# A two-layer attention and expert kernel on one core: the routed tiles in two parts, two rows to a partition

## What was changed

The 32 groups are dealt to the experts in two halves. Each half has its own region of `slot_rows`, its own counts and tables, and its own `ydram`; each rounds the experts' rows up to tiles of 256, so there are 2 x 72 tiles. The tables of the first half are made in the turn before the last, its pads are issued at the start of the last turn, and the expert weights are split into their high and low parts within the last turn. The second half's tables are made between tiles 4 to 23 of the first half, and its pads go out beside tiles 16 to 23. While the second half's tiles run, from its fifth tile on, the results of the first half are gathered (two indirect DMAs a tile) and combined (one group every four tiles). The second half's groups are combined at the end, as all were before. A tile's row load becomes one indirect DMA that brings two neighbouring rows to each partition, and the store of a tile writes two neighbouring rows from each partition. The base rows come into other buffers, since the tiles use the old ones. The spare rows behind each half's region are filled with zeros, twice as many as before.

```diff
+COMBINE_AT, COMBINE_EVERY = 4, 4
+PAD_AT = 16
+TABLE_TILES = 2 + E
+CAP = 64 * P + TILE
+
+
+HALVES = 2
+REGION = E * CAP + E * TILE
...
+    half_groups = groups // HALVES
+    half_tiles = 2 * (seqs // HALVES) * P // TILE + E
+    tiles = HALVES * half_tiles
...
+        pair_rows = slot_rows.rearrange("(n h) d -> n (h d)", h=2)
...
-        yg = ydram.rearrange("(i h p) d -> i p h d", h=2, p=P)
-        c_base = [xa, xb]
+        yg = [y_.rearrange("(i p h) d -> i p h d", h=2, p=P) for y_ in ydram]
+        c_base = [x_in, ctx_in]
         c_y = [KF[p_].bitcast(F32).rearrange("p (n d) -> p n d", d=D) for p_ in range(2)]
...
+            with loop(1, min(1 + half_groups, groups - 2)) as i:
+                run_turn(i, l0=True, l1=True, pre=True, f1=True, half=0)
+            if 1 + half_groups < groups - 2:
+                with loop(1 + half_groups, groups - 2) as i:
+                    run_turn(i, l0=True, l1=True, pre=True, f1=True, half=1)
...
+            for h in range(HALVES):
+                spare = slot_rows[h * REGION + E * CAP:(h + 1) * REGION, :]
+                sp.dma_start(spare.rearrange("(n p) d -> p n d", p=P),
+                             zeros[:, :].bitcast(I32).unsqueeze(1).to_broadcast([P, 2 * E, D])).then_inc(spare_filled, 16)
...
+            with sp.Fori(0, half_tiles // 4) as iq:
+                for par in range(4):
+                    sp.wait_ge(r_out.sem, r_out.at(iq * 4 + par, 0))
+                    sp.dma_start(yg[0][iq * 4 + par], r_y[par % 2]).then_inc(r_stored[par % 2].sem, 16)
+
+            for i in range(half_tiles, tiles):
+                g, part = divmod(i - half_tiles - COMBINE_AT, COMBINE_EVERY)
+                if part == 0 and 0 <= g < half_groups:
+                    if g:
+                        store_out(g - 1)
+                    if g == 0:
+                        sp.wait_ge(base_stored.sem, base_stored.before(groups + 1))
+                    load_base(g)
+                store_tile(i)
+            store_out(half_groups - 1)
+            for i in range(half_groups, groups):
+                load_base(i)
+                if i > half_groups:
+                    store_out(i - 1)
+            store_out(groups - 1)
...
+            def pad(h, n):
+
+                e, k = divmod(n, 2)
+                pool.indirect_dma_start(slot_rows[:, :], bass.IndirectOffsetOnAxis(pad_i[:, h, k, e:e + 1], 0),
+                                        zeros[:, :].bitcast(I32), None).then_inc(padded[h], 16)
...
+                    if f1 and not l1 and p < 2 * E:
+                        if p == 0:
+                            pool.wait_ge(tables_made[0], 1)
+                        pad(0, p)
...
-            pool.wait_ge(tables_made, 1)
-            for e in range(E):
-                for h_ in range(2):
-                    pool.indirect_dma_start(slot_rows[:, :], bass.IndirectOffsetOnAxis(pad_i[:, h_, e:e + 1], 0),
-                                            zeros[:, :].bitcast(I32), None).then_inc(padded, 16)
-            pool.wait_ge(scattered.sem, scattered.before(groups))
-            pool.wait_ge(padded, 16 * 2 * E)
-            pool.wait_ge(spare_filled, 16)
-            for i in range(tiles):
+            def load_rows(i):
                 if i >= 2:
                     pool.wait_ge(r_turned.sem, r_turned.at(i - 2, 0))
-                for h_ in range(2):
-                    pool.indirect_dma_start(r_in[i % 2][:, h_, :].bitcast(I32), None, slot_rows[:, :],
-                                            bass.IndirectOffsetOnAxis(ridx[:, h_, i:i + 1], 0))\
-                        .then_inc(r_loaded[i % 2].by(h_), 16)
-
-            pool.wait_ge(tables_made, 2)
+                pool.indirect_dma_start(r_in[i % 2].rearrange("p h d -> p (h d)").bitcast(I32), None, pair_rows,
+                                        bass.IndirectOffsetOnAxis(ridx[:, i:i + 1], 0))\
+                    .then_inc(r_loaded[i % 2].by(0), 16)
+
+            def load_results(i, c):
+                if i >= 2 and c == 0:
+                    pool.wait_ge(combined.sem, combined.at(i - 2, 0))
+                n = i * 2 * SEQS + c
+                pool.indirect_dma_start(c_y[i % 2][:, c, :], None, ydram[i // half_groups][:, :],
+                                        bass.IndirectOffsetOnAxis(yidx[:, n:n + 1], 0))\
+                    .then_inc(y_loaded[i % 2].by(c), 16)
+
+            pool.wait_ge(scattered.sem, scattered.before(groups))
+            pool.wait_ge(padded[0], 16 * 2 * E)
+            pool.wait_ge(spare_filled, 16 * HALVES)
+            for i in range(half_tiles):
+                load_rows(i)
+                if i == PAD_AT:
+                    pool.wait_ge(tables_made[1], 1)
+                if PAD_AT <= i < PAD_AT + E:
+                    pad(1, 2 * (i - PAD_AT))
+                    pad(1, 2 * (i - PAD_AT) + 1)
+            pool.wait_ge(padded[1], 16 * 2 * E)
+            per_tile = 2 * SEQS // COMBINE_EVERY
+            for i in range(half_tiles, tiles):
+                load_rows(i)
+                g, part = divmod(i - half_tiles - COMBINE_AT, COMBINE_EVERY)
+                if 0 <= g < half_groups:
+                    if g == 0 and part == 0:
+                        pool.wait_ge(tables_made[0], 2)
+                        for p_ in range(2):
+                            pool.wait_ge(r_stored[p_].sem, r_stored[p_].before(half_tiles // 2))
+                    for c in range(part * per_tile, (part + 1) * per_tile):
+                        load_results(g, c)
+            pool.wait_ge(tables_made[1], 2)
...
+            def experts_high(c):
+                act.wait_ge(w_loaded[2 + c // 2], 2 * 16)
+                act.activation(EW[0][:, c * (EXPERTS // 2):(c + 1) * (EXPERTS // 2)], experts_in[c], ACT.Copy, scale=S_W)\
+                    .then_inc(w_high, 1)
...
+                    if not l1 and f1 and p in (19, 21, 23, 25):
+                        experts_high((p - 19) // 2)
...
+                    if l1 and not l0:
+
+                        if p == 1:
+                            count_rows(0, tail.link)
+                        if p == 2:
+                            sum_tiles(tail.link)
+                        if 3 <= p < 3 + E:
+                            tile_rows(0, p - 3, tail.link)
+                        if 17 <= p < 17 + E:
+                            result_rows(0, p - 17, tail.link)
+                    if f1 and not l1 and p in (19, 21, 23, 25):
+                        experts_low((p - 19) // 2)
...
+            def combine(i, k):
+                par, ih = i % 2, i // 2
+                if k == 0:
+                    dve.wait_ge(b_loaded[par].sem, b_loaded[par].at(ih, "base"))
+                    dve.wait_ge(y_loaded[par].sem, y_loaded[par].at(ih, 2 * SEQS - 1))
+                else:
+                    dve.wait_ge(combined_first.sem, combined_first.at(i, 0))
+                for s in range(SEQS):
+                    c = k * SEQS + s
+                    n = i * 2 * SEQS + c
+                    ins = dve.scalar_tensor_tensor(out=c_base[par][:, s, :], in0=c_y[par][:, c, :],
+                                                   scalar=gate_of[:, n:n + 1], in1=c_base[par][:, s, :],
+                                                   op0=ALU.mult, op1=ALU.add)
+                ins.then_inc((combined if k else combined_first).by(0), 1)
+
+            def two_tiles(ih):
                 rows_low(ih * 2, 0)
                 hidden_low(ih * 2 - 1, 1)
                 expert_out(ih * 2 - 2, ih - 1, 0)
                 rows_low(ih * 2 + 1, 1)
                 hidden_low(ih * 2, 0)
                 expert_out(ih * 2 - 1, ih - 1, 1)
+
+
+            for ih in range(2, 2 + TABLE_TILES):
+                two_tiles(ih)
+                if ih == 2:
+                    dve.wait_ge(dispatched.sem, dispatched.at(groups - 1, 0))
+                    count_rows(1, link)
+                if ih == 3:
+                    sum_tiles(link)
+                if 4 <= ih < 4 + E // 2:
+                    for e in range(2):
+                        tile_rows(1, 2 * (ih - 4) + e, link)
+                if 4 + E // 2 <= ih < 4 + E:
+                    for e in range(2):
+                        result_rows(1, 2 * (ih - 4 - E // 2) + e, link)
+            if 2 + TABLE_TILES < half_tiles // 2:
+                with dve.Fori(2 + TABLE_TILES, half_tiles // 2) as ih:
+                    two_tiles(ih)
+            for ih in range(half_tiles // 2, tiles // 2):
+                two_tiles(ih)
+
+                g, part = divmod(2 * ih - half_tiles - COMBINE_AT, COMBINE_EVERY)
+                if part == COMBINE_EVERY - 2 and 0 <= g < half_groups:
+                    combine(g, 0)
+                    combine(g, 1)
             hidden_low(tiles - 1, 1)
             expert_out(tiles - 2, tiles // 2 - 1, 0)
             expert_out(tiles - 1, tiles // 2 - 1, 1)
-
-            for i in range(groups):
-                par, ih = i % 2, i // 2
```

(100 more changed lines are left out.)

108 lines of the change are left out of this document (38 added, 70 removed).

## What the kernel has to compute

```python
xf = x.reshape(-1, C)                                   # 16384 tokens, C = 256
shared_out = silu(xf @ sw1) * (xf @ sw3) @ sw2
s = sigmoid(xf @ router_w.T)
_, topk_idx = top_k(s + router_bias, 2)
s_sel = take_along_axis(s, topk_idx, axis=1)
gates = s_sel / (s_sel.sum(axis=1, keepdims=True) + 1e-09)
h = gelu(einsum('nd,edh->neh', xf, ew1), approximate=False)   # 8 experts, 256 hidden
y = einsum('neh,ehd->ned', h, ew2)
routed_out = einsum('ned,ne->nd', y, comb)              # comb: the two gates of a token, else 0
x = x + tanh(g_ffn[1]) * (shared_out + routed_out)
```

## The kernel as it stood

| what | before |
|---|---|
| median of 3 runs | 4389.28 us (4387.34 to 4391.15) |
| the profiled execution | 4385.97 us, span 4384.2 us |
| TensorE busy over the span | 3504.7 us (80%) |
| GpSimd busy over the span | 2657.5 us (61%) |
| VectorE busy over the span | 2874.9 us (66%) |
| turns, 0 to 3500 us: TensorE busy, DMA share, GB/s | 3051.13 us, 0.33, 89 |
| 3500 to 3600 us: TensorE busy, DMA share, GB/s | 45.94 us, 0.36, 116 |
| tiles, 3850 to 4000 us: TensorE busy, DMA share, GB/s | 138.65 us, 0.47, 146 |
| results gathered, 4200 to 4300 us: TensorE busy, DMA share, GB/s | 0.00 us, 0.65, 201 |

### Its profile

One profiled execution on the slowest core, in us unless ns is written; L12 is line 12 of the kernel. 1 busy time (PEld: TensorE's weight loads), 2 busy tenths in 40 slices (PEclk: granted clock), 3 DMA queues, 4 the chain that ended last, 5 costly groups with the idle time before them and its releaser, 6 DMA issues. The chain is left out here.

```text
span 4384.2 us, 116488 instructions
## 1 busy us (share of the span) xinstructions
PE 3504.7 (80%) x40080; PEld 2574.5 (59%) x40081; DVE 2874.9 (66%) x8102; ACT 2401.0 (55%) x4289; POOL 2657.5 (61%) x3097
## 2 busy tenths in 40 slices
PE   3898989989899898888989898889898659998000
PEld 2566666666666666666666666666666447776000
DVE  5677777777777777777766777767776555554333
ACT  3666666666666666666666666666665435554000
POOL 5466666666666666666666666665665455554776
PEclk9899999999999999999999999999999779999555
DMA  3333333333333333333333333333322334444666
GB/s 101 102 87 92 93 87 87 87 87 87 92 91 91 89 88 91 92 92 90 94 96 88 87 92 93 91 87 87 87 75 58 99 107 145 147 146 144 203 201 191
DMA packets 290302, 453.74 MB, mean 103 GB/s; under 512 B 39910, under 2 KB 164604, under 8 KB 289532
## 3 DMA queue, kind: packets, MB, share of 16 engines
q1 hardware_dynamic: 251388, 341.79, 28.3%
q0 software_dynamic: 38400, 104.91, 8.2%
HBM read 253.62 MB, written 174.06 MB: 98 GB/s over the span
## 5 line engine op out<-in xcount | busy, mean ns | idle before, releaser
L644 POOL TENSOR_TENSOR prob<-prob 128x512 f16<-128x512 f32 x1024 | 1207.4, 1188 | 172.8 <-ACT prob L1154 170.3
L1412 DVE TENSOR_REDUCE negmax<-ps 128x4 bf16<-128x512 f32 x1024 | 700.3, 684 | 630.6 <-PE ps L786 626.0
L1152 ACT ACTIVATE prob<-ps,lnP 128x512 f32<-128x512 f32 x1024 | 700.9, 684 | 233.0 <-PE ps L816 232.1
L1154 ACT ACTIVATE prob<-ps,lnP 128x512 f16<-128x512 f32 x1024 | 704.9, 688 | 0.0
L837 PE MATMUL ps<-V_h,prob 128*128 128x17 f16 x8192 | 468.8, 172 | 39.1 <-DVE mT L1417 30.9
L837 PEld LDWEIGHTS ps<-V_h,prob 128*128 128x128 f16 x8192 | 417.7, 97 | 107.6 <-issue 37.5
L786 PE MATMUL ps<-key_stack,query_stack 128*128 128x128 f16 x4096 | 410.1, 224 | 18.3 <-DMA query_stack<-queries_laid_out 11.8
L813 PE MATMUL ps<-mT,pick 128*128 128x128 bf16 x4096 | 411.3, 225 | 16.3 <-ACT prob L1154 15.7
L837 PE MATMUL ps<-V_l,prob 128*128 128x17 f16 x4096 | 409.0, 171 | 0.0
L816 PE MATMUL ps<-query_stack,key_stack 128*128 128x256 f16 x2048 | 405.6, 281 | 0.0
L722 POOL DMA_INDIRECT x_after_a<-slot_rows,ridx x272 | 258.1, 949 | 227.7 <-PE ps L1073 180.4
(11 more groups left out here) (282 smaller groups left out, 9275.8 us busy)
## 6 DMA issues: line engine op xcount, KB each, us to landing
query_stack<-queries_laid_out SPq DMA_DIRECT2D x384, 128.0 KB, 4.0
key_stack<-keys_laid_out SPq DMA_DIRECT2D x192, 256.0 KB, 3.8
ydram<-x_ln SPq DMA_DIRECT2D x136, 256.0 KB, 2.1
x_ln<-in_x SPq DMA_DIRECT2D x32, 512.0 KB, 4.0
ctx_in<-in_ctx SPq DMA_DIRECT2D x32, 512.0 KB, 3.8
queries_laid_out<-Q_h SPq DMA_DIRECT2D x64, 256.0 KB, 2.1
queries_laid_out<-Q_l SPq DMA_DIRECT2D x64, 256.0 KB, 2.4
x_in<-in_x SPq DMA_DIRECT2D x32, 512.0 KB, 5.5
```

The costliest lines, as they stand in the source:

```text
L644: pool.tensor_tensor(PL[:, v % 4, :], P32[:, v % 4, :], PH[:, v % 4, :], ALU.subtract)\
L1152: act.activation(P32[:, v % 4, :], src, ACT.Exp, bias=lnP[:, :], scale=scale)\
L1154: act.activation(PH[:, v % 4, :], src, ACT.Exp, bias=lnP[:, :], scale=scale)\
L1412: dve.tensor_reduce(negmax[:, k % 2, 4 * r:4 * r + 4], ps[:, SQ, :].rearrange("p (c k) -> p c k", c=4), AX, ALU.max, negate=True).then_inc ...
```

## Timing with the edit

New time over old: 0.9773, so faster.

| | before | after |
|---|---|---|
| median | 4389.60 us (4 runs, 4387.34 to 4391.15) | 4290.56 us (4 runs, 4285.25 to 4292.15) |
| ratio | | 0.9773, 95% interval 0.9756 to 0.9790 |
| span of the profiled execution | 4384.2 us | 4290.3 us |
| GpSimd's first row load | 3545.41 us | 3540.55 us |
| first gather of the stage that nothing hides | 4045.55 us | 4115.82 us |

The change saves 99 us, 2.3%. The last three lines of the table are the whole account of the two spans: the first row load comes 4.9 us earlier, the stretch from it to the exposed gathers grows from 500.1 to 575.3 us, 75.1 more, and the rest shrinks by 164.2 us; together 94 us off.

The account below looks back on a forecast made before the run. Three end stages hardly overlap: a gap, tiles with TensorE over 90% busy, then GpSimd's result loads with TensorE idle. 4389 - 167 - 25 + 29 + 33 + 5 = 4264, put at 4255 us; 8 in 10 between 4215 and 4295.

Parts of the forecast that it names:

- half of the gathers is hidden behind tiles: End of the kernel: 16 groups x 8 result loads x 1.3 us hidden behind tiles, 167 us off the end.
- The gap between the turns and the tiles: Between last turn's end and first row load: 25 us saved of 44.7 us, by moving tables and pads into the turns.
- the pads and the splitting of weights: Last turn: moved into it, these two lengthen it by some 10 us.
- the doubled spare rows: Before the first row load: twice the spare rows must be filled; no size of its own.
- Eight more tiles: Tile stage: each part rounds up for eight experts, so 144 tiles instead of 136, adding 29 us.
- The second part of the tiles: Tiles beside the first part's combine: 4.1 us a tile for 64 tiles, adding 33 us.
- a stall for the block of adds: Second part: low parts wait behind VectorE's eight adds every four tiles; TensorE stalls perhaps 1 to 2 us each time.
- a pace of 3.75 us set by GpSimd's issue: Second part: one row load and two result loads a tile, 3 x 1.25 = 3.75 us, more than 3.58.
- some 9 us of ease: First part of the tiles: two-row loads and longer packets ease it a little, so 4264 us was put at 4255.
- Table work between tiles: First part of the tiles: table work between them adds 5 us.
- The way to a slower kernel: Second part: nothing overlaps, 7.0 us a tile over 64 tiles, 219 us in place of 33, giving 4450 us; slower 0.03.

## Afterwards

### Why the prediction was right, and where its terms were off

The prediction said 4255 us, faster, between 4215 and 4295 us; the kernel takes 4290.56 us. Direction and mechanism held. The range held by 4 us: 134 us were forecast to be saved and 99 were, and all but one of the misses below made the kernel slower than forecast.

**The main cause: half of the gathers is hidden behind tiles.** The prediction took 167 us off the end for it. With this overlap alone undone, everything else of the change kept, the kernel took 4416.93 us, 126 us more than with it, and 28 us more than the kernel before. At the end of the span 164 us are gone (338.7 us from the first exposed gather became 174.5 us). This term was right.

**The gap between the turns and the tiles was mis-sized.** The prediction counted 25 us saved of the 44.7 us between the end of the last turn and the first row load; that load came only 4.9 us earlier. The last turn ended 26 us later (the store of its base rows went from 3498.52 to 3524.74 us), where the prediction allowed 10 us for the pads and the splitting of weights. These two cost 15.4 us: the last turn took 48.5 us before the change, 63.9 us after it, and 48.4 us with both back behind it. About 8 us more come from the turn before the last, in which VectorE makes the first part's tables: 87.3 us before the change, 95.4 after it, and 93.9 to 95.4 in the six kernels of the experiments, all of which keep the tables there. The prediction put nothing on that. No run took the tables out, but they are what the change adds to that turn. The remaining 3 us had come up earlier in the turns; in the changed kernels the end of the turn ahead of these two scatters between 3362.2 and 3370.9 us.

The last turn looked as if it had room, since GpSimd idles 10 us in it before the change. But eight of the 16 pads were issued ahead of that point, between the operations of the chain that the turn hangs on. From the end of the turn before, the normalised tokens of the last group began after 25.1 us in place of 18.4 (at 3485.94 and 3468.37 us), 6.7 us later, and the other 8.7 us are lost behind it. With both back behind the turn the kernel took 4285.13 us, no slower than with them in it.

The prediction did name the doubled spare rows as something to be filled before the first load; it gave them no size, and its sum leaves 44.7 - 25 - 10 = 9.7 us behind the last turn for everything. The fills are the wait of 16.31 us that ends last there: filled before the turns instead, with nothing else changed, the kernel took 4275.20 us, 15.4 us less.

**Eight more tiles** were to cost 29 us; at 3.56 us a tile they cost 28.5.

**The second part of the tiles** was taken at 4.1 us a tile, 33 us; it was 4.20 us and 39. The size was near, the reason half right, so the near hit is in part luck. The prediction put a stall for the block of adds on top of a pace of 3.75 us set by GpSimd's issue. The runs show that the two don't add: with the adds left out four tiles took 16.65 us, with the gathers left out 16.59, with both 16.81, and with neither, and no base rows moved beside the tiles, 14.23. The block of adds alone costs 2.4 us in four tiles, more than the 1 to 2 us that were assumed. The gathers without the adds cost 2.4 us as well: 12 DMAs at 1.25 us make 15.0 us, and GpSimd waits 1.7 us in four tiles for TensorE, which in its turn waits for rows, while VectorE waits for base rows (17.9 us in 14 waits). Which of these waits, or the DMA traffic, is behind the 1.65 us above 15.0 stays open.

**Two rows to a partition** got no term beyond some 9 us of ease. It is what makes the overlap pay: with two row loads a tile again the kernel took 4364.88 us, four tiles took 20.48 us, and GpSimd waited for TensorE only 1.8 us in 200. That three loads a tile make 3.75 us was said, but the alternative was not priced; it is 74 us. The 9 us of ease did not come from it: on tiles without gathers four tiles went from 14.35 us to 14.2, 4 us in all, but with one row to a partition put back they still took 14.23 us. Where those 4 us come from was not found.

**Table work between tiles** was taken at 5 us and cost 11. Most of it, 7.5 us, is one place: GpSimd reaches the pads of the second part at the 17th tile, waits 9.45 us for their table, and the row loads of the next tiles stand behind that wait in its queue.

**The way to a slower kernel**, in which row loads queue behind the result loads and the adds until nothing overlaps, at 7.0 us a tile, did not come: it was 4.20 us.

The measured terms are -164 for the hidden gathers, -5 for the gap, +28.5 for eight more tiles, +39 for the second part, +11 for the table work and -4 of ease, together -94.5 us, which is the difference of the two spans, 93.9 us. (The medians differ by 99 us; 5 us of that the two profiled executions do not show.) The gap, 20 us short, is the largest of the misses; the tiles, slower by 6 us in the second part and 6 in the first and eased by 5 us less, make 17.

### What to carry to other kernels

When the work of one stage is to be hidden behind another, count the instructions of the queue that will carry both. Here three indirect DMAs of 1.25 us and the adds made a tile of 3.56 us last 4.20 us, and four made it last 5.12 us; fewer and wider transfers made the room. Leave each of the added works out by itself before smoothing one of them: two limits of equal height hide each other, and removing one altogether won 3 to 4 us here, within the scatter of the changed kernel's own runs. And when a wait is taken away, look for what ends next in its place: transfers whose data was ready from the start, like the zeros here, belong ahead of the loop.

### What the runs showed of the hardware that was not expected

An indirect DMA with one index for each of 128 partitions holds GpSimd for nearly the same time with one row of 1 KB or with two of them, 2 KB, to a partition: 949 against 961 ns, and about 0.30 us of issue behind it in both.

GpSimd's indirect DMAs can be slowed by VectorE. In the last turn of the changed kernel most scatters took 0.99 us, and two took over 2.5 us. GpSimd's timeline, then VectorE's:

```profile
3505.47 0.99 POOL L702 DMA_INDIRECT slot_rows<-xd,slot_i  x1 [0.17 <-issue]
3506.76 2.52 POOL L702 DMA_INDIRECT slot_rows<-xd,slot_i  x1 [0.30 <-issue]
...
3513.30 2.76 POOL L702 DMA_INDIRECT slot_rows<-xd,slot_i  x1 [0.30 <-issue]
```

```profile
3506.15 2.29 DVE L1601 SCALAR_TENSOR_TENSOR query_stack<-key_stack,query_stack 128x2048 f16<-128x2048 f32 x1 [2.28 <-ACT query_stack L1242]
...
3512.93 2.29 DVE L1601 SCALAR_TENSOR_TENSOR query_stack<-key_stack,query_stack 128x2048 f16<-128x2048 f32 x1 [1.50 <-ACT query_stack L1242]
```

Both slow ones started within 0.7 us of an operation of VectorE with two inputs from SBUF that ran for 2.29 us, and ended at most 0.9 us after its end. The Trainium skill, in "GPSIMD Engine Reference", section Specifications, says that GpSimd shares its SBUF interfaces with VectorE and that they contend when a VectorE instruction has two SBUF inputs or runs in a 2-port mode. By that rule, the trace agrees. The same two scatters are slow in every kernel that splits the weights in the last turn. With the splitting behind the turn all scatters of the last group took 0.96 to 1.04 us, and the first three pads beside it took 2.87, 1.85 and 1.90 us in place of 0.96.

Short operations slow the DMAs less. The adds of the second part have two SBUF inputs too, but no DMA that started beside them took over 1.23 us, and from 3860 to 4060 us the gathers took 1010 ns on average with the adds and 1007 ns without them (the row loads 1020 and 948). The longest gathers, up to 1.47 us, start just behind an operation of VectorE that forms a low part from two tiles in SBUF. In the kernel without the adds, VectorE and then GpSimd:

```profile
3964.16 0.69 DVE L1785 SCALAR_TENSOR_TENSOR K_l<-x_after_b,K_h 128x512 f16<-128x512 f32 x1 [1.28 <-ACT K_h L1348]
```

```profile
3964.30 1.37 POOL L768 DMA_INDIRECT key_stack<-ydram,yidx  x1 [0.30 <-issue]
```

No run here tells how much of it reaches the kernel's time.
